# Token loads before the operand store, and a first weight slice in two parts, in a mixture-of-experts kernel

## What was changed

- `load_whole(g + 1)` is issued at the first unit of a group without the store ahead of it; `store_x(g)` is issued two units later.
- `scale(1, ...)` and `accumulate(1, ...)` move from the following unit to the end of the unit in which `accumulate(0, ...)` is done, ahead of the "lo" step of the next expert's weights.
- The first weight slice is loaded in two parts, gate/up before the tokens and down after them, and each is rounded on its own; the blocks of a slice are stored in another order.
- The preparation of the second pair's tokens is spread otherwise over the first eight units (none in the first), ScalarE rounds the second slice's sums after the first SiLU, and the gate coefficients are computed one unit later.

```diff
             def load_raw(k):
...
+                    if k == 2:
+                        sp.wait_ge(first_down_lo, 1)
...
-            load_raw(0)
+            sp.dma_start(stage[:, 0, 4 * P:8 * P], w_dram[0, 0][:, :4 * P]).then_inc(raw_landed[0], 16)
             load_tokens(0, 1)
+            sp.dma_start(stage[:, 0, STAGED_DOWN], w_dram[0, 0][:, 4 * P:]).then_inc(first_down_landed, 16)
             load_raw(1)
...
-                if 1 <= g < NP and f == 0:
+                if 1 <= g < NP - 1 and f == 0:
+                    load_whole(g + 1)
+                if 1 <= g < NP and f == 2:
                     store_x(g)
-                    if g + 1 < NP:
-                        load_whole(g + 1)
...
-        SUM_STEPS = (((T3, T1), (), (), (), (T2,), (T4,), (), ()), ((T3,), (), (), (T1,), (T2,), (T4,), (), ()))
-        HI_STEPS = (((), (T3,), (T1,), (), (), (T2, B11), (T4, B21), (B22,)),
-                    ((), (T3,), (), (), (T1,), (T2, B11), (T4, B21), (B22,)))
-        LO_STEPS = (((), (), (T3,), (T1,), (), (), (T2, T4, B11), (B21, B22)),
+        SUM_STEPS = (((), (), (T3,), (T1,), (), (T2,), (T4,), ()), ((T3,), (), (), (T1,), (T2,), (T4,), (), ()))
+        HI_STEPS = (((), (), (), (T3,), (T1,), (B11,), (T2, B21, B22), (T4,)),
+                    ((), (), (T3,), (), (T1,), (T2, B11), (T4, B21), (B22,)))
+        LO_STEPS = (((), (), (), (), (T3,), (T1,), (T2, B11, B21), (T4, B22)),
...
             # ScalarE
-            hi_raws(0)
+            act.wait_ge(raw_landed[0], 16)
+            nc.scalar.copy(w_hi[:, 0, GU], stage[:, 0, STAGED_GU]).then_inc(whi_done, 1)
...
                     if n == 0:
+                        act.wait_ge(first_down_landed, 16)
+                        nc.scalar.copy(w_hi[:, 0, DOWN], stage[:, 0, STAGED_DOWN]).then_inc(first_down_hi, 1)
                         hi_raws(1)
-                        hi_sums(1)
...
                     nc.scalar.activation(h1[:, n % 2], gu_ps[:, BX, :], ACT.Silu).then_inc(s1_done, 1)
+                    if n == 0:
+                        hi_sums(1)
...
             # VectorE
             weight_sums(0)
-            lo_raws_first(0)
+            dve.wait_ge(whi_done, 1)
+            minus(w_lo[:, 0, GU], stage[:, 0, STAGED_GU], w_hi[:, 0, GU].bitcast(F32), wlo_raws)
...
-            for n in range(NU + LAG + 2):
+            for n in range(NU + LAG):
...
-                if n >= 3 and (n - 3) % NF == NF - 1:
-                    scale(1, n - 3)
...
                 if n == 0:
+                    dve.wait_ge(first_down_hi, 1)
+                    minus(w_lo[:, 0, DOWN], stage[:, 0, STAGED_DOWN], w_hi[:, 0, DOWN].bitcast(F32), first_down_lo)
                     weight_sums(1)
...
                 if n >= 2 and (n - 2) % NF == NF - 1:
                     accumulate(0, n - 2)
-                if n >= 3 and (n - 3) % NF == NF - 1:
-                    accumulate(1, n - 3)
+                    scale(1, n - 2)
+                    accumulate(1, n - 2)
                 if ("lo", n) in prepared:
                     lo_sums(prepared["lo", n])
                     lo_raws(prepared["lo", n])
-                if n == NF - 2:
+                if n == NF - 1:
                     coefficients()
```

More of the change, by code:

```diff
@@ L35 @@
 BX, BY, BZ, BV = range(4)
-S1, S2, S3, S4, A11, A12, A22, D1, D2, A21 = range(10)
+S1, S2, S3, S4, A11, A12, A22, D1, D2 = range(9)
 NOPER = 9
-NRAW = 6
+STAGED_GATE_UP = (5, 6, 4, 7)
 B11, T3, T2, B21, T1, T4, B22 = range(7)
@@ L102, in moe_program @@
         split_lo_stored = sem("split_lo_stored")
+        first_down_landed = sem("first_down_landed")
+        first_down_hi = sem("first_down_hi")
+        first_down_lo = sem("first_down_lo")
         gates_landed = sem("gates_landed")
@@ L135, in moe_program @@
         RAWS = slice(4 * P, NOPER * P)
+        STAGED_RAWS = slice(5 * P, 10 * P)
+        GU = slice(4 * P, 7 * P)
+        STAGED_GU = slice(5 * P, 8 * P)
+        DOWN = slice(7 * P, NOPER * P)
+        STAGED_DOWN = slice(8 * P, 10 * P)
         def lo_dve(k):
@@ L158, in moe_program @@
         SUM_ORDER = (T3, T1, T2, T4)
-        HI_ORDER = (T3, T1, T2, B11, T4, B21, B22)
-        LO_ORDER = (T3, T1, T2, T4, B11, B21, B22)
-        SUM_STEPS = (((T3, T1), (), (), (), (T2,), (T4,), (), ()), ((T3,), (), (), (T1,), (T2,), (T4,), (), ()))
-        HI_STEPS = (((), (T3,), (T1,), (), (), (T2, B11), (T4, B21), (B22,)),
-                    ((), (T3,), (), (), (T1,), (T2, B11), (T4, B21), (B22,)))
-        LO_STEPS = (((), (), (T3,), (T1,), (), (), (T2, T4, B11), (B21, B22)),
+        SUM_STEPS = (((), (), (T3,), (T1,), (), (T2,), (T4,), ()), ((), (T3,), (), (T1,), (T2,), (T4,), (), ()))
+        HI_STEPS = (((), (), (), (T3,), (T1,), (B11,), (T2, B21, B22), (T4,)),
+                    ((), (), (T3,), (), (T1,), (T2, B11), (T4, B21), (B22,)))
+        LO_STEPS = (((), (), (), (), (T3,), (T1,), (T2, B11, B21), (T4, B22)),
                     ((), (), (), (T3,), (T1,), (T2,), (T4, B11), (B21, B22)))
@@ L170, in hi_count @@
         def hi_count(g, o):
-            return NX * g + (HI_ORDER if g else HI_FIRST).index(o) + 1
+            order = sum(HI_STEPS[g > 1], ()) if g else HI_FIRST
+            return NX * g + order.index(o) + 1
         def lo_count(g, o):
-            return NX * g + (LO_ORDER if g else LO_FIRST).index(o) + 1
+            order = sum(LO_STEPS[g > 1], ()) if g else LO_FIRST
+            return NX * g + order.index(o) + 1
         def prep_units(k):
@@ L269, in _ @@
                 if n == 2:
-                    for g in range(2, NP):
-                        for t in range(2):
-                            sp.dma_start(x_copy[g - 2, t], x_dram[2 * g + t]).then_inc(tokens_copied, 16)
-                if 1 <= g < NP and f == 0:
+                    for j in range(2 * (NP - 2)):
+                        sp.dma_start(x_copy[j // 2, j % 2], x_dram[j + 4]).then_inc(tokens_copied, 16)
+                if 1 <= g < NP - 1 and f == 0:
+                    load_whole(g + 1)
+                if 1 <= g < NP and f == 2:
                     store_x(g)
-                    if g + 1 < NP:
-                        load_whole(g + 1)
                 if ("sum", n + 1) in prepared:
@@ L324, in down_wait @@
                 pe.wait_ge(hlo_done[t], m + 1)
+                if m == 0:
+                    pe.wait_ge(first_down_lo, 1)
                 if m % NF == 0 and m > 0:
@@ L389, in hi_raws @@
                 if k < NF:
-                    nc.scalar.copy(w_hi[:, k, RAWS], stage[:, k % 2, RAWS]).then_inc(whi_done, 1)
+                    nc.scalar.copy(w_hi[:, k, RAWS], stage[:, k % 2, STAGED_RAWS]).then_inc(whi_done, 1)
                 else:
@@ L393, in hi_raws @@
                         act.wait_ge(split_hi_stored, 16 * (k - NF))
-                    nc.scalar.copy(split[:, 0, RAWS], stage[:, k % 2, RAWS]).then_inc(whi_done, 1)
+                    nc.scalar.copy(split[:, 0, RAWS], stage[:, k % 2, STAGED_RAWS]).then_inc(whi_done, 1)
             def hi_sums(k):
@@ L478, in blk @@
                     return stage[:, k % 2, b * P:(b + 1) * P]
+                a11, a12, a21, a22 = (blk(STAGED_GATE_UP[i]) for i in range(4))
                 dve.wait_ge(raw_landed[k % 2], 16 * (k // 2 + 1))
-                nc.vector.tensor_tensor(blk(S1), blk(A21), blk(A22), ALU.add).then_inc(s_done, 1)
-                minus(blk(S3), blk(A11), blk(A21), s_done)
+                nc.vector.tensor_tensor(blk(S1), a21, a22, ALU.add).then_inc(s_done, 1)
+                minus(blk(S3), a11, a21, s_done)
                 dve.wait_ge(s_done, 4 * k + 1)
-                minus(blk(S2), blk(S1), blk(A11), s_done)
+                minus(blk(S2), blk(S1), a11, s_done)
                 dve.wait_ge(s_done, 4 * k + 3)
-                minus(blk(S4), blk(A12), blk(S2), s_done)
+                minus(blk(S4), a12, blk(S2), s_done)
             def lo_sums(k):
@@ L497, in lo_raws_first @@
                 dve.wait_ge(whi_done, 2 * k + 1)
-                minus(w_lo[:, k, RAWS], stage[:, k % 2, RAWS], w_hi[:, k, RAWS].bitcast(F32), wlo_raws)
+                minus(w_lo[:, k, RAWS], stage[:, k % 2, STAGED_RAWS], w_hi[:, k, RAWS].bitcast(F32), wlo_raws)
             def lo_raws(k):
-                minus(split[:, 1, RAWS], stage[:, k % 2, RAWS], split[:, 0, RAWS].bitcast(F32), wlo_dve)
+                minus(split[:, 1, RAWS], stage[:, k % 2, STAGED_RAWS], split[:, 0, RAWS].bitcast(F32), wlo_dve)
             def sum_token(g, o):
@@ L657 @@
     down = np.concatenate([wd, sd[None]]).reshape(NE, NF, P, K, P)
-    w = np.concatenate([gate, up[:, :, :, 1:], down, up[:, :, :, :1]], axis=3)
+    w = np.concatenate([up[:, :, :, :1], gate, up[:, :, :, 1:], down], axis=3)
     w = np.ascontiguousarray(w.reshape(NE, NF, P, 3 * K * P))
```

## The program it belongs to

```python
g = jnp.einsum('bsd,edf->ebsf', h, Wg)
u = jnp.einsum('bsd,edf->ebsf', h, Wu)
expert_outs = jnp.einsum('ebsf,efd->ebsd', jax.nn.silu(g) * u, Wd)
expert_output = jnp.einsum('be,ebsd->bsd', gating_probs, expert_outs)
shared = jnp.einsum('bsf,fd->bsd', jax.nn.silu(h @ Sg) * (h @ Su), Sd)
sg = shared_gate_prob[:, :, None]
return x + (1.0 - sg) * expert_output + sg * shared
```

## The kernel as it stood

| what | value |
|---|---|
| time, median of 3 | 2201.82 us (2201.17 to 2202.57) |
| the profiled execution | 2201.03 us, span 2199.2 us |
| TensorE (PE) busy | 2173.5 us, 99% |
| VectorE (DVE) busy | 1442.0 us, 66% |
| ScalarE (ACT) busy | 1185.4 us, 54% |
| granted TensorE clock, mean | 0.997 |
| first real matmul begins | 9.63 us |

### One profiled run, no edit

The page is one execution under the profiler, slowest core; times in us unless marked ns, Lnnn a source line. Parts: engine busy times, 40 slices in busy tenths (PEclk is TensorE's granted clock), DMA queues, the critical chain, the costliest instruction groups (busy, mean ns, idle before and its releaser), DMA issues.

```text
span 2199.2 us, 27465 instructions
## 1 busy us (share of the span) xinstructions
PE 2173.5 (99%) x9528; PEld 1789.7 (81%) x9528; DVE 1442.0 (66%) x2358; ACT 1185.4 (54%) x2190; POOL 0.2 (0%) x4
## 2 busy tenths in 40 slices
PE   9989999999999999999999999999999999999998
PEld 6778888888888888888888888888888888888887
DVE  8767656666666656665766666665676666665555
ACT  6555555555555555555555555555555455555454
POOL 0000000000000000000000000000000000000000
PEclk9999999999999999999999999999999999999999
DMA  5344743465335733474445624473247434572200
GB/s 213 137 167 167 302 173 153 174 253 227 150 147 187 294 131 115 170 266 188 170 174 216 264 117 176 158 286 161 107 181 270 192 152 181 200 273 95 98 29 39
DMA packets 65643, 393.20 MB, mean 179 GB/s; under 512 B 7456, under 2 KB 7456, under 8 KB 52640
## 3 DMA queue, kind: packets, MB, share of 16 engines
q1 hardware_dynamic: 65360, 390.92, 46.5%
q10 hardware_dynamic: 144, 0.52, 0.1%
HBM read 263.49 MB, written 130.02 MB: 179 GB/s over the span
## 4 chain that ended last, share of the span: by engine, by line
PE 93%; DVE 4%; DMA 1%; issue 1%; ACT 1%; SPq 0%; DVEq 0%; ACTq 0%
PE gu_ps L310 20%; PE gu_ps L311 20%; PE gu_ps L312 20%; PE down_ps L319 11%; PE down_ps L320 11%; PE down_ps L321 11%; DVE work L550 1%; DMA stage<-w 1%; DVE out_acc L559 1%; DMA xop<-x_copy 0%; DVE split L474 0%; SPq L205 0%; DVE h L622 0%; DVE h L620 0%; DVE u L614 0%
## 5 line engine op out<-in xcount | busy, mean ns | idle before, releaser
L310 PE MATMUL gu_ps<-xop,w_hi 128*128 128x512 f32 x2016 | 787.8, 391 | 13.9 <-DVE u L601 10.5
L312 PE MATMUL gu_ps<-xop,w_hi 128*128 128x512 f32 x2016 | 785.4, 390 | 0.0
L311 PE MATMUL gu_ps<-xop,w_lo 128*128 128x512 f32 x2016 | 785.3, 390 | 0.0
L601 DVE TENSOR_TENSOR u<-p_sb,gu_ps 128x512 f32<-128x512 f32 x288 | 197.9, 687 | 662.6 <-PE gu_ps L312 662.3
L467 ACT ACTIVATE h<-gu_ps 128x512 f32<-128x512 f32 x288 | 172.3, 598 | 557.4 <-PE gu_ps L312 557.4
L310 PEld LDWEIGHTS gu_ps<-xop,w_hi 128*128 128x128 f32 x2016 | 378.8, 188 | 101.0 <-DVE u L601 13.5
L319 PE MATMUL down_ps<-h_hi,w_hi 128*128 128x512 f32 x1152 | 449.4, 390 | 3.7 <-DVE work L550 3.7
L320 PE MATMUL down_ps<-h_hi,w_lo 128*128 128x512 f32 x1152 | 448.5, 389 | 0.0
L321 PE MATMUL down_ps<-h_lo,w_hi 128*128 128x512 f32 x1152 | 448.3, 389 | 0.0
L312 PEld LDWEIGHTS gu_ps<-xop,w_hi 128*128 128x128 f32 x2016 | 378.9, 188 | 79.2
L311 PEld LDWEIGHTS gu_ps<-xop,w_lo 128*128 128x128 f32 x2016 | 379.0, 188 | 77.4
(11 more groups left out here) (32 smaller groups left out, 690.6 us busy)
## 6 DMA issues: line engine op xcount, KB each, us to landing
xop<-x_scratch SPq DMA_DIRECT2D x32, 3584.0 KB, 12.9
w_scratch<-split SPq DMA_DIRECT2D x128, 576.0 KB, 3.1
w_hi<-w_scratch SPq DMA_DIRECT2D x64, 576.0 KB, 4.9
w_lo<-w_scratch SPq DMA_DIRECT2D x64, 576.0 KB, 6.0
acc_scratch<-out_acc SPq DMA_DIRECT2D x32, 1024.0 KB, 4.6
out_acc<-acc_scratch SPq DMA_DIRECT2D x32, 1024.0 KB
stage<-w SPq DMA_DIRECT2D x72, 384.0 KB, 5.6
x_scratch<-xop SPq DMA_DIRECT2D x4, 3584.0 KB, 11.0
```

The source lines that it names most:

```text
L310: nc.tensor.matmul(out, w_hi[:, s, c], xop[:, x, b, 0], start=first, stop=False, skip_group_check=True)
L311: nc.tensor.matmul(out, w_lo[:, s, c], xop[:, x, b, 0], start=False, stop=False, skip_group_check=True)
L312: return nc.tensor.matmul(out, w_hi[:, s, c], xop[:, x, b, 1], start=False, stop=True, skip_group_check=True)
L601: nc.vector.tensor_tensor(u2[:, n % 2], p7_sb[:], gu_ps[:, BY, :], ALU.add).then_inc(u2_done, 1)
```

## On the chip

About level: a run takes 0.17% more time than it did.

The changed kernel takes 2205.43 us (median of 20 runs, 2203.67 to 2207.20) against 2201.71 us before (20 runs, 2200.52 to 2203.68): a ratio of 1.0017, 95% interval 1.0011 to 1.0022. It is slower, by 3.7 us. The profiled execution took 2207.04 us, its span is 2205.2 us (before 2199.2).

The account below looks back on a forecast made before the run. TensorE, busy 99% of the span, was taken to bound the kernel, so only its waits count. The terms -9.0 - 3.0 - 1.5 + 12 were given as about -1.7 us, hence 2200 us, range 2195.5 to 2205.

Parts of the forecast that it names:

- The token loads without the store ahead of them: Loads put ahead of the 3.5 MB store remove TensorE's 3.3 and 5.7 us line-601 waits, 9.0 us, plus 3.0 us slow clock.
- The lighter start: At the start, the second unit's 1.4 us wait goes as VectorE no longer sums tokens there; gains about 1.5 us.
- At eight boundaries the gate/up sum comes 1.5 us later: Once per expert, the second accumulate ahead of VectorE's next line-601 sum delays it and TensorE by 1.5 us, 12 us in all.
- the old wait for the scaling: TensorE's 0.46 us wait ahead of the same product at the boundary disappears; already netted out of the 1.5 us.
- The clock could fall behind the new waits: Eight new TensorE waits of about 2 us could each lower the clock, 1.5 us apiece, giving 2212 us; chance of slower 0.14.

## Looking back

### Why the prediction was right and wrong

The prediction was 2200 us and no change that counts; the kernel takes 2205.4 us and is slower by 0.17%, beyond the measurement's uncertainty and just above the range given (2195.5 to 2205).

The main cause of the slower time: the second tile's accumulate was moved ahead of VectorE's work for the next unit, so that once in each of eight experts TensorE waits 2.0 us for the gate/up sum, and behind some of these waits its clock falls. With the scale and the accumulate of the second tile put back, and all else as changed, the kernel took 2187.0 us, 18.5 us less; with the accumulate alone put back it took 2188.7 us; and with these two moved alone in the old kernel it took 2219.9 us against 2202.3 us. Of the 18.5 us, about 12.5 are the later sum, 4.6 the falls of the clock and 1.2 the same order of work in the first expert. The rest of the change gains 14.7 us (2201.7 to 2187.0 us), which leaves the 3.7 us.

Point by point:

- *The token loads without the store ahead of them remove two waits and the slow clock behind them, 12 us.* Right in mechanism, a little small. With the order of transfers alone changed, the kernel took 2188.1 us against 2202.8 us on the same chip, that is 14.7 us (13.6 us against the 20-run median before, 2201.7 us). In the profiled executions it was 218.59 - 205.57 = 13.0 us ahead by the end of the first expert's third pair; the one of the kernel before was among its faster ones (2201.0 us).
- *The lighter start gains about 1.5 us, as the 1.4 us wait in the second unit goes.* About right in size: the first down matmul came at 24.33 us instead of 25.90 us, 1.6 us earlier; in the whole time it is worth about 1.1 us (2187.0 us with both the new load order and the new start, 2188.1 us with the load order alone, measured on two chips). But the wait did not go, it fell from 1.38 to 0.63 us. The rest came before it, where the four traces with this start differ by up to 0.4 us among themselves.
- *At eight boundaries the gate/up sum comes 1.5 us later, 12 us in all, with the old wait for the scaling already netted out.* Right. An expert whose clock did not fall takes 241.74 to 241.77 us instead of 240.2 us, so 1.6 us each and 12.5 us in all. What it left out is small: in the first expert the two earlier pairs end in the same order of work; TensorE waits 0.3 us at each, and a pair takes 61.5 us instead of the 60.9 us with the two operations put back, 1.2 us in all.
- *The clock could fall behind the new waits, but this is the unlikely other side and not in the sum.* This is the step that failed: the sum put the falls at nothing, though no trace showed waits of 2 us to be free of them. The kernel before showed a fall behind a 3.3 us wait and none behind its 0.5 us waits or the one of 1.4 us near the start (granted clock 1.00 behind each); for 2 us it had no row. In the profiled execution the clock fell behind four of the eight waits of 2.0 us, at 1.6 us apiece. When the eight waits were filled with matmuls whose results nobody uses, with the sum as late as before, no fall was left and the kernel took 2200.8 us. The missing term is 2205.4 - 2200.8 = 4.6 us, about three falls per run.

That the 2200.8 us without falls lie so near the predicted 2200 us is in part luck: the gains came to 14.7 us where the forecast had 13.5, and the cost of the later gate/up sum to 13.7 us where it had 12. The forecast's own terms also add up to -1.5 us, not to the -1.7 us written.

The size of a fall could be read beforehand from the trace of the old kernel (1.5 us behind either long wait); how often it would come behind 2 us could not. With two to four falls added, the same sum gives 2203 to 2206 us: slower, and at its upper end beyond the stated range.

### What to carry to other kernels

When an operation is moved within an in-order engine, look at the unit where the most other work already stands ahead of a result that another engine waits for; here it was one unit in 32, and a 1.2 us operation there cost 16.7 us while the other pair boundaries felt little or nothing. If the engine that waits is TensorE, price a wait of about 2 us as the wait plus a possible stretch at half clock. And take a change apart before judging it: without the moved scale and accumulate this one took 2187.0 us against 2202.3 us before, and those two operations more than undo that gain.

### What the runs showed of the hardware

- The same idle time does not always have the same effect on TensorE's clock. Behind eight waits of 2.0 us, each after a stretch in which TensorE was busy throughout, the matmuls went on at the full rate (0.227 us apart) or for a while at about half of it (0.43 us apart); four of eight in one execution of the changed kernel, three of eight in the old kernel with the accumulate moved. Of the 20 times of the changed kernel 19 stand in three groups, near 2203.8, 2205.4 and 2207.1 us, as if two, three or four falls of 1.6 us were added to the 2200.8 us without any; only the profiled execution, with four at 2207.0 us, shows its count. What decides which wait brings one was not found: in the 8 us up to the end of each of the eight waits TensorE is busy 6.0 to 6.1 us at a granted clock of 1.00 and VectorE 7.8 us, whether a fall follows or not. The Trainium skill, "TensorE: Matmul & The Clock Gate", section "Part 1: The HAM clock gate", lists two states of the clock, half and full rate, and says that being throttled is the default which activity releases; the two steps of 0.227 and 0.43 us agree with the first, and no run here tests the second.
- Waits of 0.7 us brought no fall: with the accumulate put back and the scale left early there were eight of them, the profiled execution shows a mean clock of 1.000, and its runs lie within 0.4 us.
- On VectorE an operation that waits for the one just before it starts later than one that does not: behind an accumulate of 1.22 us an independent rounding step started 1.13 to 1.15 us after the accumulate had started, the dependent scale 1.32 to 1.36 us after. The Trainium skill, "VectorE: DVE Perf Modes", section "The DRAIN you can't avoid", reports that eight copies took the same time with a semaphore after each as with one after the last, so that it cost nothing extra there; in this kernel the wait for the operation just before came with 0.2 us.
- A 256 KB load behind a 3.5 MB store took as long to land as the store: the token loads landed after 11.4 us in the median with the store ahead of them (the stores took 11.0 us), and after 3.3 us without it.
